# First scan group reordered with split parameter loads, and attention with turned projections and a plain rope

**Profiler page.** One profiled execution on the slowest core, in us unless ns is written; L12 is line 12 of the kernel. 1 busy time (PEld: TensorE's weight loads), 2 busy tenths in 40 slices (PEclk: granted clock), 3 DMA queues, 4 the chain that ended last, 5 costly groups with the idle time before them and its releaser, 6 DMA issues. The chain is left out here.

```text
span 1088.2 us, 15529 instructions
## 1 busy us (share of the span) xinstructions
PE 917.5 (84%) x4402; PEld 471.4 (43%) x4418; DVE 915.2 (84%) x1444; ACT 725.9 (67%) x1535; POOL 821.8 (76%) x738
## 2 busy tenths in 40 slices
PE   6697989797989797757786779999999897799995
PEld 2232434343434242324554554555555443345454
DVE  4699999999999999977984477888988875589996
ACT  3785868686868686533565357777777767777772
POOL 2799898989898989954777755677787724877672
PEclk9799999999989999998999799999999999999997
DMA  5752434243534343007000232332323210000001
GB/s 162 295 203 109 196 116 196 116 196 116 196 116 194 119 189 123 1 2 137 1 0 6 79 92 80 99 95 84 96 80 104 89 46 2 1 1 12 19 20 30
DMA packets 34877, 103.84 MB, mean 95 GB/s; under 512 B 3627, under 2 KB 22443, under 8 KB 23979
## 3 DMA queue, kind: packets, MB, share of 16 engines
q1 hardware_dynamic: 34807, 103.03, 27.5%
HBM read 93.71 MB, written 8.91 MB: 94 GB/s over the span
## 5 line engine op out<-in xcount | busy, mean ns | idle before, releaser
L573 PE MATMUL m_yac<-m_hC,ident 128*128 128x512 f32 x512 | 255.3, 623 | 58.6 <-POOL m_hC L539 22.7
L529 POOL TENSOR_TENSOR m_dBu<-m_du,m_Bt 128x1024 f32<-128x1024 f32 x128 | 299.7, 2360 | 2.1 <-DVE m_du L344 1.4
L330 DVE TENSOR_TENSOR_SCAN m_dA<-m_dA,m_dBu 128x512 f32<-128x512 f32 x184 | 222.1, 1217 | 16.0 <-ACT m_dA L451 13.3
L1283 DVE TENSOR_REDUCE a_nm<-bank 128x2 f32<-128x512 f32 x256 | 168.4, 683 | 46.3 <-PE bank L1530 45.4
L1475 ACT ACTIVATE late<-bank 128x512 f32<-128x512 f32 x256 | 151.0, 600 | 72.5 <-PE bank L1530 71.4
L573 PEld LDWEIGHTS m_yac<-m_hC,ident 128*128 128x128 f32 x512 | 93.9, 195 | 202.0 <-issue 113.1
L451 ACT ACTIVATE m_dA<-m_delta,early 128x510 f32<-128x510 f32 x256 | 169.9, 677 | 0.3
L339 DVE TENSOR_TENSOR m_hC<-m_dA,m_Ct 128x512 f32<-128x512 f32 x184 | 122.6, 666 | 0.0
L1530 PE MATMUL bank<-ks,qs 72*128 72x256 bf16 x512 | 100.5, 280 | 21.1 <-DVE a_nm L1283 15.2
L539 POOL TENSOR_TENSOR m_hC<-m_hS,m_Ct 128x512 f32<-128x512 f32 x72 | 94.7, 1316 | 25.3 <-DVE m_hS L330 25.3
L1530 PE MATMUL bank<-qs,ks 99*128 99x256 bf16 x512 | 99.9, 278 | 6.2 <-ACT late L1475 4.6
(11 more groups left out here) (215 smaller groups left out, 1854.3 us busy)
## 6 DMA issues: line engine op xcount, KB each, us to landing
m_Bt<-bcd SPq DMA_DIRECT2D x32, 1024.0 KB, 5.8
m_Ct<-bcd SPq DMA_DIRECT2D x32, 1024.0 KB, 6.7
qs<-parts SPq DMA_DIRECT2D x16, 576.0 KB
ks<-parts SPq DMA_DIRECT2D x48, 192.0 KB
parts<-a_part SPq DMA_DIRECT2D x32, 192.0 KB, 2.3
out<-x_all SPq DMA_DIRECT2D x8, 256.0 KB, 2.3
early<-in_mprm SPq DMA_DIRECT2D x1, 1203.0 KB, 7.2
vx<-in_vrow SPq DMA_DIRECT2D x4, 256.0 KB
```

Of the source, the lines that this page charges most:

```text
L330: nc.vector.tensor_tensor_scan(out, decay, dBu[:, g % RD], 0.0, ALU.mult, ALU.add).then_inc(scan_ready, 1)
L529: nc.gpsimd.tensor_tensor(dBu[:, g % RD:g % RD + CH], du[:, n % 2], Bt[:, s].unsqueeze(1).broadcast_to([P, CH, GTOK]), ALU.mult).then_inc( ...
L573: return nc.tensor.matmul(out, lhsT, rhs, start=start, stop=stop)
L1283: nc.vector.tensor_reduce(nm[:, slot % 2, q, 2 * pair:2 * pair + 2], s1[i % 2][:], AX.X, ALU.max, negate=True).then_inc(max_ready, 1)
```

**Old kernel.**

- median of 3 runs: 1088.41 us (1087.82 to 1094.38)
- profiled execution, its own time: 1090.02 us
- its span, granted TensorE clock: 1088.2 us, 0.954 of full speed
- busy: TensorE matmul: 917.5 us (84%)
- busy: VectorE: 915.2 us (84%)
- busy: GpSimd: 821.8 us (76%)
- busy: ScalarE: 725.9 us (67%)

**Reference program.**

```python
# scan block (D_MODEL 128, D_INNER 256, D_STATE 16)
xz = (inp - mean(inp)) @ W_in;  x, z = split(xz)
x = silu(depthwise_conv4(x) + conv_b)
Bm, Cm = split(x @ W_x);  delta = softplus(x @ W_dt + b_dt)
h = exp(delta * A) * h + delta * B * x;  y = sum_s(h * C)      # over 256 steps
out = ((y + x * D) * silu(z)) @ W_out + inp
# attention (16 maps of 8 dimensions: 8 heads x 2)
q = rope(x @ Wq.T); k = rope(x @ Wk.T); v = x @ Wv.T
# rope: x * cos + rot * sin, rot = stack([-x2, x1]) of neighbouring pairs
a = softmax(q1 k1) v - lam * softmax(q2 k2) v                  # then norm, Wo, residual
```

**Patch.** Start: the parameters land in three transfers (w_in, conv_r, the rest). The taps' product `wk` no longer waits for the copy of `wz`. In group 0, B and C are projected after delta, into another bank, and taken after softplus; delta is summed on VectorE instead of GpSimd; two one-element activations load the tables of Silu and Exp ahead of their use.

Attention: q and k are projected already turned (dimensions on partitions), together with a second copy from weights whose neighbouring rows are exchanged, so that the rope is two products and a sum on whole tiles. The transposes of q and k and the copy `qkT` go; v is projected by itself at unit 0 of the next step, and ScalarE copies it from PSUM (before: GpSimd, from SBUF).

```diff
 # start, SyncE
-sp.dma_start(k.mprm[:], io["mprm"]).then_inc(k.mprm_loaded, 16)
+for (a, b), loaded in ((MAMBA_COLS["w_in"], k.w_in_loaded), (MAMBA_COLS["conv_r"], k.conv_r_loaded),
+                       ((MAMBA_COLS["conv_r"][1], MAMBA_N), k.mprm_loaded)):
+    sp.dma_start(k.mprm[:, a:b], io["mprm"][:, a:b]).then_inc(loaded, 16)
 # VectorE
-dve.wait_ge(k.mprm_loaded, 16)
-dve.wait_ge(wz_ready, 1)
+dve.wait_ge(k.conv_r_loaded, 16)
+dve.wait_ge(wcent_done, 1)
 for t in range(TAPS):  # wk
...
 for c in range(CH):
+    dve.wait_ge(sp_step, 7)
+    nc.vector.tensor_tensor(delta[:, 0, c], sp_a[:, c], sp_r[:, c], ALU.add).then_inc(delta_ready, 1)
     drive_factor(0, c)
 # GpSimd
-for c in range(CH):
-    sum_delta(0, c)
 # ScalarE, step(m, i)
 if i == 10:
     silus(m)
+    if m == 0:
+        table(ACT.Exp)
-if i == 14:
+if i == (14 if m else 22):
     took_bc(m)
...
 act.wait_ge(zeros_ready, 1)
+table(ACT.Silu)
+act.wait_ge(zeros_ready, 2)
 took_xT(0)
-act.wait_ge(k.mprm_loaded, 16)
 act.wait_ge(wcent_done, 1)
+act.wait_ge(wk_ready, TAPS)
 # TensorE
-pe.wait_ge(k.mprm_loaded, 16)
+pe.wait_ge(k.w_in_loaded, 16)
 pe.wait_ge(center_ready, 1)
 mm(pp[1][:], center[:], w_in).then_inc(wcent_done, 1)
+pe.wait_ge(k.mprm_loaded, 16)
 for c in range(CH):  # w_out product
...
 pe.wait_ge(wk_ready, TAPS)
-pe.wait_ge(wz_ready, 1)      # now ahead of conv(0, 1)
 # TensorE, step(m, i)
-if i == 8:
+if i == 8 and m:
     bc_proj(m)
 if i == 10:
     dt_proj(m, 0)
 if i == 12:
     dt_proj(m, 1)
+if i == 14 and m == 0:
+    bc_proj(m)               # into yac[0]
```

```diff
 # attention, GpSimd
-def rotate(m, s):            # 2 products with cos, 8 strided products with sin, 1 sum
+def rotate(m):
+    pool.wait_ge(qk_ready, 2 * m + 2)
+    for dst, src, table in ((rc, qk[:, 0], cos), (rs, qk[:, 1], sin)):
+        last = nc.gpsimd.tensor_tensor(dst[:], src, table.unsqueeze(1).broadcast_to([P, 2, SEQ]), ALU.mult)
     last.then_inc(rope, 1)
+    pool.wait_ge(rope, 2 * m + 1)
     nc.gpsimd.tensor_tensor(rot[:], rc[:], rs[:], ALU.add).then_inc(rope, 1)
-def values(m, s):            # 2 copies of v, at unit 5
 # residual_high: res = rot - part[0] (before: qkT - part[0]); residual_middle no longer waits for pv_done
 # ScalarE
 if u == 0 and has(n, 3):
-    act.wait_ge(qk_turned, m + 1)
+    act.wait_ge(rope, 2 * m + 2)
-    nc.scalar.activation(qkT[:], mb[:], ACT.Copy).then_inc(split_a, 1)
-if u == 1 and has(n, 3):
-    nc.scalar.activation(part[:, 0].rearrange(...), mb[:], ACT.Copy).then_inc(split_a, 1)
+    nc.scalar.activation(part[:, 0], rot[:], ACT.Copy).then_inc(split_a, 1)
+if u == (1 if lone(n) else 3) and has(n, 3):
+    act.wait_ge(v_done, m + 1)
+    wait(act, pv_done, HG * n)
+    nc.scalar.activation(vx[:, (slot + 3) % RING, :, :, 0:VW], mb[:, 0:SEQ].rearrange(...),
+                         ACT.Copy).then_inc(v_ready, 1)
 # units 5 and 6: the copy from PSUM is 128x512 (before: 128x384)
 # TensorE
 if u == 0 and has(n, 3):
-    pe.wait_ge(rope, 4 * m + 4)
+    wait(pe, qk_ready, 2 * m + 2)
-    for a in range(2):
-        for t in range(TS):
-            last = nc.tensor.transpose(mb[:, at:at + P], rot[:, t, P * a:P * a + P], ident)
+    for t in range(TS):
+        last = mm(mb[:, P * t:P * t + P], xT[:, P * t:P * t + P], wqkv[:, 4 * P:5 * P])
+    last.then_inc(v_done, 1)
 if u in ((6, 8) if lone(n) else (4, 5)) and has(n, 4):
     if t == 0:
         pe.wait_ge(xT_ready, m + 1)
-        wait(pe, split_a, 3 * (n + 3) + 2)
+        wait(pe, v_ready, m)
-    mm((mb, mb if lone(n) else ma)[t][:, 0:3 * P], xT[:, P * t:P * t + P], wqkv).then_inc(qkv_done, 1)
+    for z in range(2):
+        last = mm((mb, mb if lone(n) else ma)[t][:, SEQ * z:SEQ * z + SEQ],
+                  wqkv[:, P * (2 * t + z):P * (2 * t + z) + P], xT[:])
+    last.then_inc(qk_done, 1)
```

More of the change, by code:

```diff
@@ L43 @@
 MAMBA_COLS, MAMBA_N = layout([
-    ("w_in", 2 * DI), ("w_x", CH * 2 * NS), ("w_dt", CH * DI), ("w_out", CH * DM),
-    ("conv_r", TAPS * DI), ("conv_b", CH), ("b_dt", CH), ("skip", CH), ("decay", CH * NS),
+    ("w_in", 2 * DI), ("conv_r", TAPS * DI), ("w_x", CH * 2 * NS), ("w_dt", CH * DI), ("w_out", CH * DM),
+    ("conv_b", CH), ("b_dt", CH), ("skip", CH), ("decay", CH * NS),
 ])
@@ L51 @@
 ATT_COLS, ATT_N = layout([
-    ("wqkv", 3 * DM), ("wo", DM), ("cos", 2 * DM), ("sin", 2 * DM), ("lam", 32), ("lnwc", 1), ("lnbc", 1),
+    ("wqkv", 5 * DM), ("wo", DM), ("cos", 2 * DM), ("sin", 2 * DM), ("lam", 32), ("lnwc", 1), ("lnbc", 1),
 ])
@@ L246, in mamba_phase @@
         zero = sb("zero", [P, 2, 1])
+        spare = sb("spare", [P, 2, 2])
         dA = [ps(f"dA{i}", [P, 2, SEQ]) for i in range(RA)]
@@ L351, in leave @@
                     nc.vector.tensor_tensor(yg[:, c], yac[c][:], gate[:, c], ALU.mult).then_inc(y_step, 1)
+            nc.vector.memset(zero[:], 0.0).then_inc(zeros_ready, 1)
             nc.vector.memset(xT[:], 0.0).then_inc(zeros_ready, 1)
-            nc.vector.memset(zero[:], 0.0).then_inc(zeros_ready, 1)
             dve.wait_ge(k.ident_loaded, 16)
@@ L363, in _ @@
                                         ALU.mult).then_inc(wk_ready, 1)
+            dve.wait_ge(k.mprm_loaded, 16)
             for c in range(CH):
@@ L419, in took_bc @@
                 wait(act, bc_out, 16 * m)
-                nc.scalar.activation(bcs[:], pp[0][0:2 * NS, :], ACT.Copy).then_inc(bc_took, 1)
+                nc.scalar.activation(bcs[:], (pp[0] if m else yac[0])[0:2 * NS, :], ACT.Copy).then_inc(bc_took, 1)
             def softplus(m, c, step):
@@ L486, in step, with table @@
                     took_xT(m + 1)
+            def table(func):
+                nc.scalar.activation(spare[:, n_tables[0]], zero[:, :, 0], func)
+                n_tables[0] += 1
+            n_tables = [0]
             act.wait_ge(zeros_ready, 1)
+            table(ACT.Silu)
+            act.wait_ge(zeros_ready, 2)
             took_xT(0)
-            act.wait_ge(k.mprm_loaded, 16)
             act.wait_ge(wcent_done, 1)
+            act.wait_ge(wk_ready, TAPS)
             nc.scalar.activation(wz[:], pp[1][:, DI:2 * DI], ACT.Copy).then_inc(wz_ready, 1)
@@ L583, in conv @@
                 pe.wait_ge(xT_ready, m + 1)
+                if m == 0 and c == 1:
+                    pe.wait_ge(wz_ready, 1)
                 wait(pe, z_took, CH * m)
@@ L598, in bc_proj @@
                 pe.wait_ge(u_ready, CH * m + CH)
+                if m == 0:
+                    pe.wait_ge(wo_ready, 1)
                 for c in range(CH):
-                    last = mm(pp[0][0:2 * NS, :], w_x[:, 2 * NS * c:2 * NS * c + 2 * NS], u[:, m % 2, c],
+                    last = mm((pp[0] if m else yac[0])[0:2 * NS, :], w_x[:, 2 * NS * c:2 * NS * c + 2 * NS], u[:, m % 2, c],
                               c == 0, c == CH - 1)
@@ L604, in dt_proj @@
             def dt_proj(m, mc):
-                if mc:
+                if m == 0:
+                    pe.wait_ge(u_ready, CH)
+                elif mc:
                     pe.wait_ge(bc_took, m + 1)
@@ L621, in accumulate @@
                     if n == 0 and c == 0:
-                        pe.wait_ge(wo_ready, 1)
+                        pe.wait_ge(bc_took, 1)
                 if i in (SKIP_AT, SKIP_AT + 1):
@@ L1124, in col @@
         return prm[:, a:b]
-    wqkv, wo = col("wqkv"), col("wo")
-    cos = col("cos").rearrange("p (t c) -> p t c", t=TS)
-    sin = col("sin").rearrange("p (t c) -> p t c", t=TS)
+    wqkv, wo, cos, sin = (col(n) for n in ("wqkv", "wo", "cos", "sin"))
     lam4 = sb("lam4", [P, 2, HD])
@@ L1136, in attention_phase @@
     xT = sb("xT", [P, SEQ])
[L1137 to L1141, removed]
+    qk = sb("qk", [P, 2, 2, SEQ])
+    rc = sb("rc", [P, 2, SEQ])
+    rs = sb("rs", [P, 2, SEQ])
+    rot = sb("rot", [P, 2, SEQ])
     part = sb("part", [P, 3, 2, SEQ], BF16)
@@ L1181, in attention_phase @@
     xT_ready = sem("xT_ready")
-    qkv_done = sem("qkv_done")
-    qkv_ready = sem("qkv_ready")
+    qk_done = sem("qk_done")
+    qk_ready = sem("qk_ready")
     rope = sem("rope")
+    v_done = sem("v_done")
     v_ready = sem("v_ready")
-    qk_turned = sem("qk_turned")
     split_a = sem("split_a")
@@ L1379, in copy_x @@
             nc.gpsimd.tensor_copy(xin[:], k.x_all[:, bass.ds(TS * m, TS), :]).then_inc(x_ready, 1)
-        def rotate(m, s):
-            b = 4 * m
-            qk = qkv[:, s % 2, :, 0:2 * P]
-            pool.wait_ge(qkv_ready, 2 * m + 2)
-            for t in range(TS):
-                last = nc.gpsimd.tensor_tensor(rc[:, t].rearrange("p (a c) -> p a c", a=2),
-                                               qk[:, t].rearrange("p (a c) -> p a c", a=2),
-                                               cos[:, t].unsqueeze(1).broadcast_to([P, 2, P]), ALU.mult)
-            last.then_inc(rope, 1)
[L1391 to L1400, removed]
-            nc.gpsimd.tensor_tensor(rot[:], rc[:], rs[:], ALU.add).then_inc(rope, 1)
@@ L1403, in values @@
-        def values(m, s):
[L1404 to L1407, removed]
+        def rotate(m):
```

(80 more changed lines are left out.)

**Forecast.** It took one chain from the parameters' landing to the first scan as the start's bound, and nearly full VectorE and TensorE in the attention; 4 us from the start plus 0 to 1 from the fill gave 1084 us, range 1078 to 1092.

**After the run.** Run time stayed within half a per cent, down by 0.39%.

| | before | after |
|---|---|---|
| median of 20 runs | 1092.09 us | 1088.09 us (1083.86 to 1094.17) |
| ratio of after to before | | 0.9961, 95% interval 0.9945 to 0.9976 |
| profiled execution, its own time; span | 1090.02; 1088.2 us | 1083.86; 1082.1 us |
| busy: GpSimd | 821.8 us | 791.7 us |
| busy: TensorE, VectorE, ScalarE | 917.5, 915.2, 725.9 us | 923.6, 919.0, 726.4 us |

A forecast was written before the change was run, and what follows sets the result against it.

The forecast's parts named there:

- The first scan moves from 38.7 to about 35 us, and B's landing becomes its bound: Start: B, stored at about 25.2 us with a 5.8 us broadcast, lands near 33; scan at about 35, gain 4 us.
- The weight product and the convolution gain 2.3 us: Start: w_in landing first starts the weight product about 2.3 us earlier; the convolution gains only that, awaiting the w_out product.
- Two table loads leave the chain: Start, chain to the first scan: two table loads of 1.28 us each no longer lie on it.
- Delta's chain alone: Start: by the path through delta alone, without B's bound, the first scan would start 6 to 7 us earlier.
- The scan block carries the gain to the end: Scan phase: paced throughout by VectorE and GpSimd, so the start's gain of 4 us reaches the end.
- GpSimd's shorter rope gains nothing: Attention: plain rope saves GpSimd about 2.4 us a batch, but its next step waits 1.13 us for ScalarE: no gain.
- TensorE's columns stay equal: Attention: TensorE's columns stay 1,280 a batch, with ScalarE's copies about equal.
- TensorE's wait for v is absorbed by its wait for VectorE: Attention, unit 4: v's copy waits behind a 0.60 us exponential; unit 7's 0.86 us wait absorbs it, else 0.8 us a batch.
- 0 to 1 us from the shorter fill: Attention: a shorter fill adds 0 to 1 us of gain.

**Why the prediction was right, and where it wasn't.**

The forecast was 1084 us from the 1088.41 us measured for before until then, a gain of 0.41%; measured were 1088.09 against 1092.09 us, 0.39% by the ratio. That the two agree so closely is in part luck: several terms missed, in both directions, as listed below. The main cause that the traces show is the start: over four traces with the old start and four with the new one, the first scan comes at 40.4 and 36.1 us, and the 440 us of the scan block behind it don't change, so 4.3 us reach its end. With the start's part of the change alone the kernel measured 0.9964 and 0.9959 of before. The times alone do not single the start out: with the attention's part alone it measured 0.9956 and 0.9959. Only the stages of the traces do, in which the attention's part nets 0.4 us (four traces against six).

- *The first scan moves from 38.7 to about 35 us, and B's landing becomes its bound.* Right. It came at 34.10, and GpSimd's first product was released by the landing of B. B and C were stored at 25.23 us, forecast 25.2. The landing took 4.7 us from its issue (26.90 to 31.62) and not the median of 5.8, which is why the scan came at 34.1 and not at 35.
- *The weight product and the convolution gain 2.3 us because w_in lands first; the w_out product waits for the last transfer.* The size is right, the way is not. The product gained 1.6 us (9.00 to 7.42) and then waited for VectorE; the w_out product didn't wait; the rest came from the taps' product, which no longer waits for ScalarE's copy. The convolution started 2.1 us earlier in the two profiles, 2.6 us over all traces: the single transfer let it start between 13.13 and 14.28 us, the split ones at 11.04 to 11.06 each time.
- *Two table loads leave the chain.* Wrong, one does. With the two early loads taken out again, du was complete 1.28 us later counted from the end of the convolution, and the first scan came 1.1 to 1.5 us later. Silu's load had been hidden: before, the second half of u waited 1.41 us for TensorE behind it. The prediction read two loads on ScalarE and did not ask what ScalarE waited for next. The Trainium skill, "ScalarE: Activation LUTs", section "What ACT_TABLE_LOAD costs", gives about 1283 ns for the load and 1380 ns more of drain. The load is 1.28 us in these traces, but no second part is seen, and the measurement decides: before, the load ended at 18.19 us and its activation started at 18.21.
- *Delta's chain alone would bring the scan 6 to 7 us forward: the loads, B and C behind delta, delta summed on VectorE.* Somewhat too much. du was complete at 30.35 us instead of 36.01, 5.7 us earlier: 2.1 by the convolution, 1.28 by the one load, 1.36 by the order, 0.94 by VectorE's sum. Most of the order's 1.36 was lost again, as B then landed last: with B and C put first again, the first scan came only 0.3 us later from the convolution's end, with du as the last wait. The prediction had the ends of the two chains some 3 us apart (du before 30, B near 33); they were 1.3 us apart.
- *The scan block carries the gain to the end.* Right: 440.3 to 440.8 us in ten traces.
- *GpSimd's shorter rope gains nothing.* Right as far as steps go: GpSimd's busy time fell by 27 us with the attention's part alone (821.8 to 794.5 and 794.2, 1.7 us a batch, forecast 2.4), and where neither DMA nor clock intervened the step stayed (17.55 us before, 17.57 after, from batch 8 to batch 9).
- *TensorE's columns stay equal, so nothing is charged for its work.* The count is right, the time is not. A float32 product runs as two instructions and a transposition as one, so products in the place of transpositions cost more: 46.1 to 47.6 us over the 16 batches instead of 39.3, about 0.5 us a batch.
- *TensorE's wait for v is absorbed by its wait for VectorE.* Right, with room that the prediction didn't know it needed. The wait for v cost 1.0 us over all batches (0.3 to 1.9 in the six traces), not 0.8 in each; the waits for VectorE's row maxima fell by 8.5 us in the attention by itself (10.1 to 1.6) and took up most of the longer products too. That so much was there to take up is luck.
- *0 to 1 us from the shorter fill.* The sum held, the terms did not. The stretch up to the first exponential is 2.1 us shorter, batches 0 to 7 are 4.1 us longer, the rest 2.4 us shorter, each over four traces against six. The prediction missed that in the first batches, which wait for DMA, the longer projection stands ahead of the row maxima's transposition, on the chain that the DMA of the next batch waits for: in batch 0 the way from one landing to the transposition took 7.25 us instead of 6.46.

Not settled is what the attention's part adds. Its stages net 0.4 us, but it was timed at 0.9956 and 0.9959 by itself, and before against itself at 0.9978. Its executions ran at a mean granted clock of 0.955 and 0.956, before's at 0.949 and 0.950, so a gain by fewer falls of the clock is a rival that the times support and that no run isolates. On top of the new start the attention added 0.1% by the ratios where both were timed on one chip (0.9951 against 0.9959), 2.2 us by the means, within the noise of 12 runs each.

**What to carry to other kernels.**

A start is a race of several chains: take the end of each, and a removed wait is worth only the distance to the next chain. A table load cost nothing here where the engine's next operand came later anyway, so read the idle time behind it. Count TensorE's work in instructions of the trace and not in columns, as a transposition and a float32 product of equal columns took different times. In a pipeline, a longer piece is absorbed where its engine waits for another one and costs where it stands ahead of a DMA's trigger; an easier engine off that chain brought no shorter step. And a difference of 0.4% between kernels that scatter by 1% has to be read from stages of several traces, with the times of both halves of a change side by side.

**What the runs showed of the hardware.**

The same 16 matmuls of the first convolution took 7.14 us in some executions and up to 9.99 in others, of one kernel too (7.14 and 9.09 in two of the changed kernel): where they take longer, TensorE's weight loads follow each other by 0.85 us at first and by 0.43 later, and the moment of the rise varies. The Trainium skill, "TensorE: Matmul & The Clock Gate", section "What's actually happening", tells of two effective clocks, 1.2 and 2.4 GHz. The spacings agree with that factor of two. The earlier start did not shorten the convolution: over four traces against four it was 0.7 us longer with the new start (8.95 against 8.29), which may be chance. Falls of the clock in single batches of the attention cost about 3 us each. These two make most of the 5.5 us between the two profiles of the changed kernel, but not of the 9.7 us between the two of before, of which 6.7 lie between the FFN and the first exponential.

At a granted clock of 1.00 the transposition of 512 float32 columns took 0.60 us and float32 products of 256 columns 0.61: each product stands in the trace as two instructions, each transposition as one.
